# Graph transformer layer and four-hop attention: written orders for first periods, a split MLP tail, five more idle products

## The chip, the cores and the metric

The kernel runs on one core of a Trainium2 chip. The metric is the device time of one execution in microseconds (us), less is better. The engines: TensorE (PE) does matrix products and transposes, VectorE (DVE), ScalarE (ACT) and GpSimd (POOL) work on tiles, SyncE (SP) starts transfers. Each engine takes its instructions in the order in which they are written and meets the others through semaphores.

## What is computed

64 graphs of 128 nodes with 256 features go through a graph-transformer layer (attention under an adjacency mask, then an MLP), and the result through an attention whose probabilities are applied four times. Cut to what matters:

```python
nx = _ln(x, ln1_g, ln1_b)
q, k, v = nx @ wq + bq, nx @ wk + bk, nx @ wv + bv          # 8 heads of 32
scores = einsum('bhqd,bhkd->bhqk', q, k) / np.sqrt(HD) + where(adj > 0, 0.1 * adj * adj, -inf)
x1 = x + (softmax(scores) @ v) @ wo + bo
x = x1 + gelu(_ln(x1, ln2_g, ln2_b) @ w1 + b1) @ w2 + b2
q, k, v = x @ Wq.T + bq, x @ Wk.T + bk, x @ Wv.T + bv
pros = softmax(where(adj == 0, -16384.0, q @ k.T))
z = z_init = v
for _ in range(4):
    z = 0.9 * pros @ z + 0.1 * z_init
out = _ln(x + z) * gamma + beta
```

## The kernel before

The graphs go in 16 groups of four; a group is two pairs of graphs. Three phases follow each other, each a block of instruction lists, one list for each engine: `attention_phase`, `mlp_phase` and `hop_phase`. All groups pass one phase before the next begins, and `x` stays in the SBUF tile `acts`. Matrix products with weights are made from parts in fp32r: the operand and the weight are split in a high and a low part (`split_low_half`, `split_weight_parts`), and three products are summed.

**Attention** is pipelined over periods `t`, in which parts of the groups t-1 to t+3 are mixed. For a group g: `norm_stats` and `normalise` (DVE; the root on POOL, `root`), `project` chunks 0 and 1 (four transposes each into banks 4 and 5; ACT copies them as the high half, DVE makes the low half), chunks 2 to 5 (q and k, six 512-column products each, copied by ACT), 6 and 7 (v, twelve 256-column products each, copied by `values` on DVE). `scores(g, pair)` fills banks 0 to 3. Then eight slots or rounds (two heads of both graphs of a pair): `mask_round` (DVE), `exponentials` (ACT), `invert_sums` (DVE), `normalise_round` (POOL). Eight units follow: `transpose_probs` (PE, needs the POOL products of its pair and the mask rounds that read the bank it overwrites), `copy_probs` (ACT), `weigh` (PE), `take_attention` (DVE, after every second `weigh`, and the next one waits for it), `output` (PE), `add_output` (DVE). `mask(g, step)` on POOL makes the mask from the adjacency. SP's `load(g + 2)` waits for `residual(g)`, `mask(g, 4)` and `normalise(g)`, since the tiles are two deep. `keep_busy(n)` (L550) issues n products whose results nobody reads. `fold_mlp_shift` (L502) makes the folded MLP bias from one-column products, read on DVE at L983.

**The MLP** (`group`, L1103) does for each group eight up chunks (six 512-column products each) and eight down chunks (twelve 256-column products each), the down chunk m - 2 behind the up chunk m, then the transposes for the next group and the last two down chunks. For the last group those transposes are `hop_transpose`, the first two chunks of the hop phase. ACT applies gelu, DVE splits the hidden tile (ring of four). `mlp_add_down` adds the sum in banks 6 and 7 to `acts`.

**The hops** have the same projections, scores, rounds and units, with `keep_round` (a product with the mask) ahead of each `mask_round`; then for each pair four times `forward` (PE), `copy_hop` (ACT), `back` (PE), `take_hop` (DVE), in banks 6 and 7. `z_parts` and `residual` (POOL) prepare what is added. PERIODS (L1292) runs the loops from t = -2, and hand-written lists end the phase. `mask(g)` on POOL writes `fill` and `keep`. `project(g + 1, 0)` needs `values(g, 0)`, and `project(g + 1, 1)` needs `values(g, 1)`, as they share banks.

## Time and profile before

| | us |
|---|---|
| median of 3 runs | 1212.04 (1211.72 to 1212.66) |
| profiled execution, time | 1212.52 |
| profiled execution, span from first to last instruction | 1210.7 |
| PE busy in the span | 1181.6 (98%) |
| DVE busy | 1001.9 (83%) |
| ACT busy | 815.8 (67%) |
| POOL busy | 638.0 (53%) |
| mean granted PE clock | 0.991 |

Attention takes about the first 380 us, the MLP lasts to about 753 us and the hops to the end. A share of busy time over the whole span says little, as the stages differ: read it by stretches. PEclk is the granted clock of TensorE as a share of its upper level, 2.4 GHz; 0.50 is the lower level, 1.2 GHz. In a list by time, a bracket at the end of a line is the idle time of the engine in front of it and what ended it. Ends of matrix instructions are modelled and overlap, so their cadence is read from starts.

### The profile page before, as it was taken

How to read it: one execution, taken by the hardware profiler on the slowest of the kernel's cores; microseconds unless marked ns; L12 is line 12 of the kernel's file. 1: busy time of each engine (PE TensorE's matmuls, PEld its weight loads, DVE VectorE, ACT ScalarE, POOL GpSimd, SP SyncE). 2: the span in 40 equal slices, each digit the busy share in tenths (PEclk: the TensorE clock that was granted, in tenths of full speed). 3: DMA queues.
4: the chain of work that ended last, by engine and by line, in shares of the span. 5: the costliest groups of instructions: out<-in, count | busy, mean ns of one | idle time of the engine just before them, and what ended most of it. 6: DMA issues, size and time to landing. Idle time of an engine off the chain costs nothing. (4 is left out here: it accounts for less than half of the span.)

```text
span 1210.7 us, 36979 instructions
## 1 busy us (share of the span) xinstructions
PE 1181.6 (98%) x13418; PEld 1026.5 (85%) x13418; DVE 1001.9 (83%) x3878; ACT 815.8 (67%) x2791; POOL 638.0 (53%) x553
## 2 busy tenths in 40 slices
PE   8999999999999999999999999899999999999986
PEld 8778888787887999999999999688888888888875
DVE  7899989988887767767766774689999999999997
ACT  3799899898986222222222222788998898889984
POOL 6787878878764111211211130457766666667673
PEclk9899999999999999999999999899999999999999
DMA  5110010110001000000000000000100010000001
GB/s 183 50 54 28 28 54 28 47 35 28 28 2 38 8 0 0 0 0 0 0 0 0 0 2 8 10 11 28 37 29 29 28 46 29 29 29 28 29 20 46
DMA packets 15324, 31.79 MB, mean 26 GB/s; under 512 B 1600, under 2 KB 4672, under 8 KB 15168
## 3 DMA queue, kind: packets, MB, share of 16 engines
q1 hardware_dynamic: 12480, 25.96, 6.5%
q10 hardware_dynamic: 2688, 3.81, 0.9%
q8 instruction: 90, 1.47, 0.5%
q14 instruction: 66, 0.54, 0.2%
HBM read 21.38 MB, written 8.39 MB: 25 GB/s over the span
## 5 line engine op out<-in xcount | busy, mean ns | idle before, releaser
L1132 ACT ACTIVATE hid<-bank,b_folded 128x512 f32<-128x512 f32 x128 | 87.9, 689 | 242.0 <-PE bank L186 242.0
L1361 POOL TENSOR_TENSOR h_probs<-h_probs,shares 128x512 f32<-128x512 f32 x128 | 132.6, 1041 | 168.7 <-DVE shares L1864 168.4
L708 ACT ACTIVATE probs<-probs,least 128x128 f32<-128x128 f32 x512 | 198.2, 395 | 14.6 <-DVE least L812 12.3
L1697 ACT ACTIVATE h_probs<-h_probs,h_least 128x128 f32<-128x128 f32 x512 | 198.1, 396 | 4.0 <-DVE h_least L1852 3.7
L397 POOL TENSOR_TENSOR probs<-probs,a_shares 128x512 f32<-128x512 f32 x128 | 131.4, 1040 | 75.5 <-DVE a_shares L839 73.2
L1163 DVE CAST hid_hi<-hid 128x512 fp32r<-128x512 f32 x128 | 84.5, 660 | 75.4 <-ACT hid L1132 71.7
L1097 PE MATMUL bank<-w_hi,hid_hi 128*128 128x256 f32 x512 | 145.7, 285 | 0.0
L1097 PE MATMUL bank<-w_hi,hid_lo 128*128 128x256 f32 x512 | 144.8, 283 | 0.0
L1097 PE MATMUL bank<-w_lo,hid_hi 128*128 128x256 f32 x512 | 144.8, 283 | 0.0
L159 POOL TENSOR_SCALAR var_eps<-moments 128x4 f32<-128x4 f32 x16 | 3.6, 228 | 235.3 <-DVE moments L154 235.3
L1852 DVE CUSTOM_DVE_ANT_0 h_probs<-bank,fill 128x128 f32<-128x128 f32 x512 | 117.5, 285 | 9.8 <-DVE bank L1838 3.5
L812 DVE CUSTOM_DVE_ANT_0 probs<-bank,bias 128x128 f32<-128x128 f32 x512 | 116.2, 283 | 10.1 <-PE bank L247 5.9
L1488 PE MATMUL bank<-h_probsT,z 128*32 128x128 f32 x3968 | 122.3, 274 | 1.9 <-DVE z L1878 1.9
L1488 PEld LDWEIGHTS bank<-h_probsT,z 128*32 128x32 f32 x3968 | 104.2, 110 | 12.1 <-issue 4.9
L186 PE MATMUL bank<-xnT_hi,w_hi 128*128 128x512 f32 x256 | 101.1, 395 | 0.0
L1097 PEld LDWEIGHTS bank<-w_hi,hid_hi 128*128 128x128 f32 x512 | 97.8, 191 | 3.9
L1097 PEld LDWEIGHTS bank<-w_lo,hid_hi 128*128 128x128 f32 x512 | 97.8, 191 | 3.5
L186 PE MATMUL bank<-xnT_hi,w_lo 128*128 128x512 f32 x256 | 100.8, 394 | 0.0
L1697 ACT ACTIVATION_READ_ACCUMULATOR h_probs<-h_probs,h_least 128x1 f32 x512 | 100.4, 196 | 0.0
L186 PE MATMUL bank<-xnT_lo,w_hi 128*128 128x512 f32 x256 | 99.6, 389 | 0.0
L708 ACT ACTIVATION_READ_ACCUMULATOR probs<-probs,least 128x1 f32 x512 | 99.5, 194 | 0.0
L1097 PEld LDWEIGHTS bank<-w_hi,hid_lo 128*128 128x128 f32 x512 | 97.8, 191 | 0.0
(154 smaller groups left out, 3522.8 us busy)
## 6 DMA issues: line engine op xcount, KB each, us to landing
xin<-x_in SPq DMA_DIRECT2D x16, 512.0 KB, 3.7
out<-y SPq DMA_DIRECT2D x31, 256.0 KB, 2.0
adj_sb<-adj_in SPq DMA_DIRECT2D x16, 256.0 KB, 3.9
h_adj_sb<-adj_in SPq DMA_DIRECT2D x16, 256.0 KB, 3.1
acts<-w ACTq DMA_DIRECT2D x2, 1024.0 KB, 12.2
rows<-vec_rows ACTq DMA_DIRECT2D x1, 640.0 KB, 7.6
acts<-wq ACTq DMA_DIRECT2D x1, 256.0 KB, 4.7
acts<-wk ACTq DMA_DIRECT2D x1, 256.0 KB, 5.0
```

The costliest lines, as they stand in the source:

```text
L159: nc.gpsimd.tensor_scalar(var_eps[:, :], moments[:, :, 1], EPS, None, ALU.add)\
L186: last = nc.tensor.matmul(to[:, :], w[:, k, m * 128:(m + 1) * 128], a[:, k, :], start=(n == 0), stop=(n == len(todo) - 1))
L397: nc.gpsimd.tensor_tensor(part, part, shares[slot % 2][:, :, :].unsqueeze(3) .broadcast_to([128, PAIR, KH, N]), ALU.mult).then_inc(normali ...
L708: last = nc.scalar.activation(probs[pair][:, j, h, :], probs[pair][:, j, h, :], ACT.Exp, scale=-1.0, bias=least[pair][:, j, h:h + 1], accu ...
L812: last = nc.vector.tensor_tensor_reduce(out=probs[pair][:, j, h, :], in0=score_bank[r][:, (2 * j + half) * N:(2 * j + half + 1) * N], in1= ...
L1097: last = nc.tensor.matmul(acc[j // 2][:, (j % 2) * F:(j % 2 + 1) * F], a[:, j * N:(j + 1) * N], w[:, m, :], start=(m == 0 and n == 0 and j ...
L1132: nc.scalar.activation(hid[m % RING][:, :], (bank[m % RING] if of is None else of)[:, :], ACT.Gelu, bias=b1_folded[:, m:m + 1]).then_inc(g ...
L1163: nc.vector.tensor_copy(hid_hi[r][:, :], hid[r][:, :]).then_inc(hid_hi_ready, 1)
L1361: nc.gpsimd.tensor_tensor(part, part, shares[slot % 2][:, :, :].unsqueeze(3) .broadcast_to([128, PAIR, KH, N]), ALU.mult).then_inc(normali ...
L1488: product = nc.tensor.matmul(to[D * c:D * (c + 1), (2 * j + half) * N:(2 * j + half + 1) * N], z_[:, j, h * D:(h + 1) * D], probsT[pair][: ...
L1697: last = nc.scalar.activation(probs[pair][:, j, h, :], probs[pair][:, j, h, :], ACT.Exp, scale=-1.0, bias=least[pair][:, j * H + h:j * H + ...
L1852: last = nc.vector.tensor_tensor_reduce(out=probs[pair][:, j, h, :], in0=score_bank[r][:, q * N:(q + 1) * N], in1=fill[g % 2][:, PAIR * pa ...
```

## The change

- Five more `keep_busy` products ahead of the first transposes.
- `fold_mlp_shift(0)` and `(1)` on PE are moved, the first between `project(1, 0)` and `project(1, 1)`, the second behind `project(1, 3)`.
- DVE's periods -1 and 0 of attention become a written list. `norm_stats(3)` moves to period 1, and each piece of the split of the MLP weights to one period later.
- POOL makes `root(2)` and `mask(2, 0)` later in its period 1.
- The last MLP group does its ups 6 and 7 without downs between, downs 4 and 5 behind `hop_transpose`, and downs 6 and 7 inside the hop phase. `mlp_add_down` of that group moves into DVE's hop list. The tile `h_probs0` gets another place, clear of `w2`.
- The first periods of the hops, t = -2 to 1, become written lists on PE, ACT, DVE and POOL; the loops start at t = 2. POOL makes both first masks at once.

The diff, cut, indentation shortened; the rest of the hop lists has the same pieces as the loops had, in a changed order:

```diff
             normalise_round(t - 1, 3)
-        if 2 <= t + 1 < GROUPS:
+        if 3 <= t + 1 < GROUPS:
             root(t + 1)
         if t + 1 == GROUPS:
             mlp_root(pool, 0)
         if 1 <= t < GROUPS:
             mask(t, 4)
-        if 1 <= t + 1 < GROUPS:
+        if 1 <= t + 1 < GROUPS and t != 1:
             mask(t + 1, 0)
         if 0 <= t - 1 < GROUPS:
             normalise_round(t - 1, 4)
+        if t == 1:
+            root(2)
         if 0 <= t - 1 < GROUPS:
             normalise_round(t - 1, 5)
+        if t == 1:
+            mask(2, 0)
         if 0 <= t - 1 < GROUPS:
...
     pe.wait_ge(consts_ready, 2)
     keep_busy(11)
     fold_norm_shift(("wq",))
-    keep_busy(9)
+    keep_busy(14)
...
+        if t == 0:
+            fold_mlp_shift(0)
         if 0 <= t - 1 < GROUPS:
             transpose_probs(t - 1, 5)
...
-        if t == 0:
-            fold_mlp_shift(0)
         if 0 <= t < GROUPS:
             scores(t, 1)
-        if t == 0:
-            fold_mlp_shift(1)
         if 0 <= t - 1 < GROUPS:
             weigh(t - 1, 6)
...
+        if t == 0:
+            fold_mlp_shift(1)
         if 0 <= t < GROUPS:
             transpose_probs(t, 0)
...
+    def fold_mlp_bias():
+        dve.wait_ge(fold_ready, 2)
+        nc.vector.tensor_tensor(b1_folded[:, :], wo_bank[:, 0:MC], cols[:, COLS["b1"]], ALU.add)\
+            .then_inc(b1_ready, 1)
+
...
-    for t in range(-1, GROUPS):
-        if t == 0:
-            values(0, 0)
+    mask_round(0, 0)
+    mask_round(0, 1)
+    values(0, 0)
+    mask_round(0, 2)
+    values(0, 1)
+    mask_round(0, 3)
+    invert_sums(0, 0)
+    split_low_half(dve, 1, 0, hi_ready, lo_ready)
+    invert_sums(0, 1)
+    split_low_half(dve, 1, 1, hi_ready, lo_ready)
+    fold_output_bias()
+    invert_sums(0, 2)
+    residual(0)
+    mask_round(0, 4)
+    invert_sums(0, 3)
+    mask_round(0, 5)
+    mask_round(0, 6)
+    mask_round(0, 7)
+    invert_sums(0, 4)
+    fold_mlp_bias()
+    norm_stats(2)
+    residual(1)
+    invert_sums(0, 5)
+    split_weight_parts("wo")
+    take_attention(0, 0)
+    invert_sums(0, 6)
+    normalise(2)
+    invert_sums(0, 7)
+    mask_round(1, 0)
+    values(1, 0)
+    mask_round(1, 1)
+
+    for t in range(1, GROUPS):
         if 0 <= t < GROUPS:
             values(t, 1)
         if 0 <= t < GROUPS:
...
-            fold_output_bias()
-            residual(0)
         if 0 <= t - 2 < GROUPS:
             add_output(t - 2, 1)
-        if 0 <= t - 1 < KH + MC:
-            split_mlp_low(t - 1)
+        if 0 <= t - 2 < KH + MC:
+            split_mlp_low(t - 2)
         if 0 <= t < GROUPS:
             invert_sums(t, 0)
         if 1 <= t + 1 < GROUPS:
             split_low_half(dve, t + 1, 0, hi_ready, lo_ready)
...
-            split_mlp_high(t)
+        if 0 <= t - 1 < KH + MC:
+            split_mlp_high(t - 1)
         if 0 <= t < GROUPS:
             invert_sums(t, 1)
         if 0 <= t - 1 < GROUPS:
...
             split_low_half(dve, 0, 1, m_hi_ready, m_lo_ready)
-        if t == 0:
-            split_weight_parts("wo")
-            norm_stats(2)
+        if t == 1:
+            norm_stats(3)
         if 0 <= t < GROUPS:
             invert_sums(t, 2)
         if 0 <= t < GROUPS:
             mask_round(t, 4)
-        if t == 0:
-            dve.wait_ge(fold_ready, 2)
-            nc.vector.tensor_tensor(b1_folded[:, :], wo_bank[:, 0:MC], cols[:, COLS["b1"]],
-                                    ALU.add).then_inc(b1_ready, 1)
         if 0 <= t - 1 < GROUPS:
             add_output(t - 1, 0)
...
     def group(g, prev, nxt):
         for m in range(MC):
             up_chunk(g, m)
-            if m >= 2:
+            if m >= 2 and (nxt or m < MC - 2):
                 down_chunk(g, m - 2)
         if nxt:
             mlp_transpose(pe, g + 1)
@@ -1111,7 +1144,7 @@
             pe.wait_ge(x2_added, 2)
             for half in range(KH):
                 hop_transpose(half)
-        for m in (MC - 2, MC - 1):
+        for m in ((MC - 2, MC - 1) if nxt else (MC - 4, MC - 3)):
             down_chunk(g, m)

...
-probs = [sb(s, f"h_probs{i}", [128, PAIR, H, N]) for i in range(2)]
+probs_behind = sb(s, "h_probs1", [128, PAIR, H, N])
+sb(s, "under_w2", [128, PAIR, H, N])
...
+probs = [sb(s, "h_probs0", [128, PAIR, H, N]), probs_behind]
...
+
+PERIODS = range(2, GROUPS - 1)
...
+
+    mask(0)
+    mask(1)
+    normalise_round(0, 0)
+    normalise_round(0, 1)
+    normalise_round(0, 2)
+    normalise_round(0, 3)
+    normalise_round(0, 4)
+    normalise_round(0, 5)
+    z_parts(0)
+    normalise_round(0, 6)
+    normalise_round(0, 7)
+    normalise_round(1, 0)

...
+    down_chunk = mlp_end["down_chunk"]
+    project(0, 2)
+    project(0, 3)
+    project(0, 4)
+    project(0, 5)
+    scores(0, 0)
+    project(0, 6)
+    down_chunk(GROUPS - 1, MC - 2)
+    project(0, 7)
+    project(1, 0)
+    project(1, 1)
+    down_chunk(GROUPS - 1, MC - 1)
+    scores(0, 1)
+    project(1, 2)
+    project(1, 3)
+    transpose_probs(0, 0)
+    project(1, 4)
+    transpose_probs(0, 1)
+    transpose_probs(0, 2)
+    project(1, 5)
+    transpose_probs(0, 3)
+    project(1, 6)
+    scores(1, 0)
+    forward(0, 0, 0)
+    project(1, 7)
+    back(0, 0, 0)
+    project(2, 0)
+    project(2, 1)
+    transpose_probs(0, 4)
+    forward(0, 0, 1)
+    transpose_probs(0, 5)
+    project(2, 2)
+    back(0, 0, 1)
+    transpose_probs(0, 6)
...
         nc.scalar.activation(zT[1][:, j, :], one_bank[j][:, 0:F], ACT.Copy, scale=1.0 - ALPHA)\
             .then_inc(one_copied[j], 1)

+    project(0, 2)
+    project(0, 3)
+    project(0, 4)
+    project(0, 5)
+    exponentials(0, 0)
+    exponentials(0, 1)
+    project(1, 0)
+    project(1, 1)
+    exponentials(0, 2)
+    exponentials(0, 3)
+    project(1, 2)
+    exponentials(0, 4)
+    project(1, 3)
+    copy_probs(0, 0)
+    exponentials(0, 5)
+    copy_probs(0, 1)
+    project(1, 4)
+    copy_probs(0, 2)
+    project(1, 5)
+    copy_probs(0, 3)
+    exponentials(0, 6)
+    exponentials(0, 7)
...
             out=y[last % 2][1][:, j, :], in0=y[last % 2][1][:, j, :], scalar=rstd[:, PAIR + j:PAIR + j + 1],
             in1=row("beta"), op0=ALU.mult, op1=ALU.add).then_inc(one_ready[j], 1)

+    keep_round(0, 0)
+    keep_round(0, 1)
+    mask_round(0, 0)
+    keep_round(0, 2)
+    mask_round(0, 1)
+    values(0, 0)
+    keep_round(0, 3)
+    values(0, 1)
+    mask_round(0, 2)
+    invert_sums(0, 0)
+    mask_round(0, 3)
+    split_low_half(dve, 1, 0, hi_ready, lo_ready)
+    invert_sums(0, 1)
+    split_low_half(dve, 1, 1, hi_ready, lo_ready)
+    invert_sums(0, 2)
+    keep_round(0, 4)
+    mask_round(0, 4)
+    invert_sums(0, 3)
+    keep_round(0, 5)
+    keep_round(0, 6)
+    mask_round(0, 5)
+    mask_round(0, 6)
+    keep_round(0, 7)
+    invert_sums(0, 4)
+    mask_round(0, 7)
+    invert_sums(0, 5)
     mlp_add_down(dve, GROUPS - 1)
+    values(1, 0)
+    keep_round(1, 0)
+    invert_sums(0, 6)
+    mask_round(1, 0)
+    keep_round(1, 1)
...
```

## Rows read from the trace of the kernel before

**Rows 1.** By stretch: length, busy us of PE, PEld, DVE, ACT, POOL, then PEclk
```profile
0.00:84.00 84.00, 77.55 (x715) 65.70 (x716) 70.08 (x318) 54.48 (x205) 60.02 (x56) 0.94 0.27 94
84.00:744.00 660.00, 658.22 (x5607) 572.19 (x5606) 511.53 (x1823) 370.76 (x1204) 289.84 (x242) 1.00 0.05 17
744.00:800.00 56.00, 49.26 (x494) 41.45 (x493) 33.59 (x154) 37.10 (x128) 22.37 (x17) 0.94 0.02 6
800.00:1160.00 360.00, 359.35 (x5872) 317.28 (x5873) 345.39 (x1434) 322.59 (x1152) 240.95 (x213) 1.00 0.09 30
1160.00:1211.00 51.00, 37.24 (x740) 29.92 (x739) 41.27 (x152) 30.89 (x106) 24.80 (x28) 0.96 0.09 33
```

**Rows 2.** The same columns, finer stretches of the start and the passage
```profile
24.30:29.00 4.70, 4.35 (x62) 3.98 (x60) 4.45 (x21) 2.77 (x12) 2.07 (x2) 1.00 0.01 3
29.00:35.80 6.80, 6.80 (x25) 5.93 (x25) 6.23 (x27) 3.67 (x18) 2.57 (x3) 0.50 0.37 116
35.80:49.40 13.60, 11.27 (x120) 8.91 (x118) 11.00 (x61) 11.30 (x46) 10.34 (x10) 1.00 0.19 60
49.40:52.90 3.50, 2.92 (x14) 2.93 (x15) 3.47 (x24) 2.48 (x13) 3.25 (x3) 0.51 0.00 0
...
760.10:767.80 7.70, 3.90 (x54) 3.32 (x53) 6.44 (x25) 4.21 (x16) 0.00 (x0) 0.90 0.01 2
767.80:773.20 5.40, 5.40 (x14) 3.80 (x14) 2.47 (x19) 3.19 (x15) 4.82 (x3) 0.51 0.00 0
773.20:798.50 25.30, 22.36 (x321) 18.59 (x320) 18.09 (x95) 22.38 (x89) 16.08 (x13) 1.00 0.05 12
```

**Rows 3.** TensorE in time: start, us, line, xcount [idle before <-releaser]
```profile
6.87 2.25 PE L555 MATMUL bank<-ident 128*128 128x128 f32 x18
10.40 1.09 PE L218 MATMUL bank<-ident,xn 128*128 128x128 f32 x8 [1.27 <-DVE xn L796]
...
25.76 1.84 PE L510 MATMUL bank<-cols,acts 128*128 128x1 f32 x16
...
28.63 3.26 PE L510 MATMUL bank<-cols,acts 128*128 128x1 f32 x16
...
49.98 1.12 PE L485 MATMUL bank<-ident,probs 128*128 128x128 f32 x4 [1.97 <-POOL probs L397]
```

**Rows 4.** VectorE in time, first period of attention
```profile
44.51 1.41 DVE L783 BATCH_NORM_STATS2 stats<-xin 128x6 f32<-128x256 f32 x4 [2.42 <-DMA xin<-x_in]
...
48.63 0.17 DVE L839 RECIPROCAL a_shares<-sums 128x4 f32<-128x4 f32 x1
```

**Rows 5.** The page's groups: busy us, mean ns, idle before
```profile
L1361 POOL TENSOR_TENSOR h_probs<-h_probs,shares 128x512 f32<-128x512 f32 x128 | 132.6, 1041 | 168.7 <-DVE shares L1864 168.4
...
L1697 ACT ACTIVATE h_probs<-h_probs,h_least 128x128 f32<-128x128 f32 x512 | 198.1, 396 | 4.0 <-DVE h_least L1852 3.7
...
L1852 DVE CUSTOM_DVE_ANT_0 h_probs<-bank,fill 128x128 f32<-128x128 f32 x512 | 117.5, 285 | 9.8 <-DVE bank L1838 3.5
```

**Rows 6.** TensorE in time, end of MLP and first hop periods
```profile
749.38 1.04 PE L218 MATMUL bank<-ident,acts 128*128 128x128 f32 x8
...
753.13 0.40 PE L225 MATMUL bank<-xnT_hi,wq_hi 128*128 128x512 f32 x1
...
758.59 0.28 PE L234 MATMUL bank<-wv_hi,xnT_hi 128*128 128x256 f32 x1
...
760.12 1.17 PE L247 MATMUL bank<-h_kT,h_qT 32*128 32x128 f32 x32
...
765.74 0.63 PE L218 MATMUL bank<-ident,acts 128*128 128x128 f32 x4 [2.39 <-DVE z L1827]
```

**Rows 7.** ScalarE in time: copy of `project(0,5)`
```profile
758.79 0.69 ACT L1686 ACTIVATE h_kT<-bank,cols 128x512 f32<-128x512 f32 x1 [0.67 <-PE bank L225]
```

**Rows 8.** VectorE in time: first `keep_round`, and `values(0,1)`
```profile
761.43 0.70 DVE L1838 TENSOR_TENSOR bank<-bank,keep 128x512 f32<-128x512 f32 x1 [0.51 <-PE bank L247]
...
764.91 0.69 DVE L1827 TENSOR_TENSOR z<-bank,rows 128x512 f32<-128x512 f32 x1
```

107 lines of the change are left out of this document (104 added, 3 removed).

## Prediction

> **What bounds the kernel now.** I read the busy time of the engines by long stretches first. TensorE (PE) is the bound: in 84 to 744 us it is busy 658.22 of 660, in 800 to 1160 us 359.35 of 360 [rows 1]. The next engine is VectorE (DVE), 345.39 of 360 in the hop part, so there it has some 4% of slack and no more. Three places are left where PE loses time: the first 84 us (6.45 us not busy, clock 0.94), the passage from the MLP to the hops (744 to 800 us: 6.74 us not busy, clock 0.94) and the end after 1160 us [rows 1]. The change touches the first two. What it wins there is kept, since the stretches behind them are PE running without a gap.
>
> I then took the finer stretches [rows 2]. A loss is a wait, or time at the lower clock level (1.2 instead of 2.4 GHz), which costs about half of itself. **Start**, 24.3 to 52.9 us: waits of 0.35 + 2.33 + 0.58 = 3.26 us; low clock 6.8 us x 0.50 = 3.4 and 2.92 x 0.49 = 1.4. Together 8.1 us. **Passage**, 760.1 to 798.5 us: waits 3.80 + 2.94 = 6.74 us; low clock 5.4 x 0.49 = 2.65. Together 9.4 us. So no more than 17.5 us can be had here; the sum asks how much of it the new orders give back.
>
> **Idle products.** Five more calls of `keep_busy` are ten more matrix instructions (nine calls show as 18) at 2.25/18 = 0.125 us, 1.25 us. PE waits 1.27 us just there for `xn` from DVE, and the transposes start at 10.40 whatever PE does [rows 3]. Gain nothing, cost nothing; if each took 0.13 us it would cost 0.03. The clock shows no fall there now, so nothing is won by it either.
>
> **First period of attention.** Three edits. (1) `norm_stats(3)` leaves period 0. Before, DVE stood at it 2.42 us for the transfer of x(3), up to 44.51, and only then came `take_attention(0,0)` and the last `invert_sums` at 48.63 [rows 4]; PE waited 1.97 us for the POOL product that this releases, and `transpose_probs(0,4)` began at 49.98 [rows 3]. (2) The second mask rounds move ahead of `fold_output_bias` and `residual(0)`, and the splits of `wo` behind the masks. (3) The one-column products of `fold_mlp_shift` go between `project(1,0)` and `project(1,1)`, and behind `project(1,3)`; in 25.76 to 31.8 they stood in two blocks round `scores(0,1)` [rows 3].
>
> I walked the new order from 24.3 us, each step at its length in the trace: a v or q/k chunk 1.4 to 1.5 us, transposes 0.45, a block of fold products 1.8 [rows 3], scores 1.1, a mask round 0.86, the exponentials of a round 1.55, a POOL product 1.04 [rows 5]. `project(1,0)` 24.3, folds 24.8, `project(1,1)` 26.6, `scores(0,1)` 27.0 to 28.1; then PE waits for the low half that hangs on `project(1,1)`: copy on ScalarE (ACT) to 27.9, split on DVE to 28.5, so 0.5 us is lost here (a wait that takes the place of the old 0.35). `project(1,2)` and `(1,3)` to 31.4, folds to 33.2, four units with `project(1,4)`, `(1,5)` to 38.2, `project(1,6)`, `scores(1,0)`, `project(1,7)` to 42.6. DVE meanwhile: `residual(0)` comes two mask and split steps later, so the load of x(2), for which SP waits on it, goes about 2 us later and `norm_stats(2)` stands some 0.7 us, up to 35.1; the masks are ahead of it and nobody waits. `take_attention(0,0)` at 40.3, `normalise(2)` to 43.2, `invert_sums(0,7)` 43.3, its POOL product to 44.4. `transpose_probs(0,4)` at 44.5: PE waits 1.0 us there, and some 1.1 us more in short waits up to 50 us because DVE, not PE, paces the units 5 to 7. `output(0,0)` at 49.8, then 0.3 us in the next units. Waits 2.9 us in all against 3.26: the gain is not there but in the clock, and in the second low stretch, which followed the long wait. `norm_stats(3)` (1.41 us and its aggregate [rows 4]) is paid in period 1 in front of `invert_sums(1,2)`; the weight pieces that move a period later take about 1 us away from there, and I find 0.3 us of it on PE (counted above).
>
> Of the clock: before 29.0 us PE had done four transposes, sixteen one-column products, 32 score products and the first of the next sixteen, recorded busy 4.35 of 4.70 us, and the clock fell [rows 2, 3]. The new order up to 29 us is much the same with four more transposes and 0.5 us of waiting. I take it that the clock falls there again, but that full products follow at once, so that it comes back as it did after 49.4 (3.5 us at the low level [rows 2]), not after 6.8: cost 1.7 us. After: 2.9 + 1.7 = 4.6 against 8.1, **gain 3.5 us**. Ends: 5.2 without a fall, 1.8 if it stays down as long as before.
>
> **Passage from MLP to hops.** Before, PE does the last up and down chunks, `scores(0,0)` at 760.12, and then runs dry: DVE has `keep_round`, `mask_round` and `values(0,1)` in front of the transposes of group 1 (PE resumes at 765.74 after 2.39 us, then waits for the low half, and the clock has fallen) [rows 2, 6]. The change takes down chunks 4 and 5 out from between the last ups and lays them behind the transposes, and lays 6 and 7 behind `scores(0,0)` and behind `project(1,1)`, work for just this hole; `project(0,6)` goes behind the scores too. Let u = 0 be the end of the last up. Before, two down chunks stood between there and the transposes at 749.38; a down chunk has the twelve 256-column products of a v chunk, 1.43 us and with its hand-over 1.53 (758.59 to 760.12), so u = 0 is 749.38 - 2.9 = 746.5 [rows 6]. Transposes and two downs take 3.75 us, four q/k chunks 5.46 (753.13 to 758.59) [rows 6]: u = 9.2. New wait: `scores(0,0)` now stands right behind `project(0,5)` and needs its copy, which ACT begins 0.20 us after the chunk and holds 0.69 [rows 6, 7]; 0.95 us lost. Scores 10.2 to 11.3, `project(0,6)`, down 6, `project(0,7)` to 15.8. DVE starts `keep` 1.3 us after the scores start [rows 6, 8], so 11.5; two keeps, mask, keep, mask, `values(0,0)` to 15.6 (0.6 to 0.7 for a keep or `values`, 4 x 0.23 for a mask round [rows 5, 8]): no wait for `project(1,0)`. `values(0,1)` at 16.8, `project(1,1)` waits 0.65. Down 7 to 18.9; `mask_round(0,3)` is through at 18.6, `scores(0,1)` runs to 20.0. Low halves at 19.8: 0.1. From here ACT works without a pause: exponentials 2 and 3 to 21.1, q copy, exponentials 4, and so on at 4 x 0.387 = 1.55 a round [rows 5]. PE waits 0.3 for the fourth POOL product before `transpose_probs(0,0)` (22.9), 0.1 to 0.2 for each of `project(1,6)`, `scores(1,0)` (30.4) and `back(0,0,0)` (33.3), 0.3 for `project(2,2)` (36.4). `mlp_add_down` sits on DVE at 26.5 to 27.7; behind it are `values(1,0)` and `keep_round(1,0)`, whose inputs come at 29.3 and 30.6, and `forward(0,0,0)`, which needs it, comes at 30.4: free. `mask(1)` on POOL is done in the MLP, where POOL idles. Waits 0.95 + 0.65 + 1.4 = 3.0, taken as 3.4 since my steps leave out some handovers; no single one is near the 2.4 us after which the clock fell before, so no low stretch. 9.4 - 3.4 = **gain 6.0 us** (4.5 to 7).
>
> **Sum.** The profiled execution has a span of 1210.7 us and a time of 1212.5, 0.5 above the median of 1212.04. 1210.7 - 3.5 - 6.0 = 1201.2 for the span; from the median 1212.0 - 9.5 = **1202.5 us**. The moved tile `h_probs0` and the rest of the hop orders I cost at nothing: the lists join the loop at period 2 with the same work done, and DVE then stands to PE as before.
>
> **Rivals.** (a) *No fall at the start.* The moved products keep the clock up at 29 us. It saves 1.7 us: **1200.8**. For it: the one-column blocks are now apart, with full products between. Against it: it fell before in nearly the same work with PE recorded busy [rows 2]. The Trainium skill ("TensorE: Matmul & The Clock Gate", What's actually happening) says that the chip sets this clock "based on how busy the PE has been recently". By that rule nothing but a 0.5 us wait speaks for a fall, and the time would be this rival's; the fall at 29.0 in a busy stretch does not agree with it. (b) *The holes only move.* DVE or ACT is later than walked, PE waits 2.4 us or more at `project(1,1)` or `transpose_probs(0,0)`, and the clock falls again for 5.4 us: 1 + 2.65 us back, **1206**. Against it: my longest wait there is 0.95. (c) *Nothing is left*, within 2.4 us of before: only if the DVE slack of 4% in the hops is used up by DVE entering them later, which would make DVE the bound for the whole part; but DVE starts its masks 3.4 us earlier against the MLP's end (u = 11.5 against 761.43 [rows 8]). **1211**. (d) *Slower.* ACT in the passage: between u = 18 and 33 it is full, with the copies that free PE's banks queued behind exponentials. Each us by which it falls behind is a us of PE. It has to lose more than 12 us on these 15 for the sum to turn; with 14: **1216**.
>
> **Chances.** Forecast 0.50, (a) 0.25, (b) 0.19, (c) 0.04, (d) 0.02. Less than 0.2% (2.4 us) is what a measurement of this kernel can't tell from no change. Forecast, (a) and (b) are all faster: 0.94, same 0.04, slower 0.02. The range takes in (a) with a passage that gains 7, 1199.5, and (b) with a short extra wait, 1206.8.
>
> **What would show it.** Right: `transpose_probs(0,4)` of attention at 44 to 46.5 us; one low stretch of some 3.5 us near 29 and none near 50; `scores(0,0)` of the hops 3.4 us earlier by the passage and 3.5 by the start, at 753.2; no low stretch and under 4 us of waits in the 40 us behind it; the stretches from there on as full as before. Wrong: a low clock in the passage, DVE waiting for x(2) past 36 us, or PE not full after 800 us, which would say that DVE or ACT has become the bound.

## The result and the profile after

The changed kernel takes **1202.27 us** (median of 5 runs, 1201.83 to 1204.19), the kernel before on the same chip 1212.66 us (1211.72 to 1214.18). The ratio is 0.9919, 95% interval 0.9904 to 0.9933: 8 to 12 us faster. The forecast was 1202.5. The total is right; its two terms were off in opposite directions. Against a median before of 1212.04 the forecast was a gain of 9.5 us, and measured are 10.4 between the medians and 10.2 between the two profiled spans.

The profiled execution of the changed kernel has a time of 1202.33 us and a span of 1200.5, against 1210.7. These are the long stretches again, with the columns of rows 1:

```profile
0.00:84.00 84.00, 77.16 (x741) 64.70 (x742) 71.15 (x335) 57.25 (x216) 62.71 (x58) 1.00 0.27 94
84.00:744.00 660.00, 657.89 (x5600) 571.70 (x5600) 511.45 (x1808) 369.11 (x1194) 290.06 (x242) 1.00 0.05 17
744.00:800.00 56.00, 54.47 (x626) 47.46 (x628) 40.19 (x186) 45.15 (x159) 24.91 (x19) 1.00 0.02 7
800.00:1160.00 360.00, 357.78 (x5903) 315.36 (x5896) 347.11 (x1443) 321.69 (x1148) 245.37 (x215) 1.00 0.09 30
```

Against [rows 1] the granted clock of the first 84 us went from 0.94 to 1.00, while PE's busy time there hardly moved (77.55 to 77.16 us). So the start has as much waiting as before, and no low clock. In the passage, 744 to 800 us, the clock went from 0.94 to 1.00 and the time not busy from 6.74 to 1.53 us. The stretches behind both are as full as they were: the 357.78 of 360 us, where it was 359.35, hold a wait of 1.2 us for VectorE and 0.3 us for ScalarE near the end of the hops. They stand at 1150 to 1160 us now and stood at 1160 to 1170 us before; PE is busy 8.49 of 10 us there in both.

To see *where* the 10.2 us of span come from I compare the starts of the same work in both traces: PE issues 64 blocks of scores (two for each group of attention, then two for each group of the hops), and the start of a block before minus its start after is the **lead** of the changed kernel at that place. It is a running sum, so a loss shows as a fall.

| block of scores, its start before | forecast lead | lead after |
|---|---|---|
| attention, first at 20.23 us | 0 | -0.4 |
| attention, `scores(1,1)`, 56.64 | 3.5 | 4.7 |
| attention, group 4, 112.72 | 3.5 | 2.4 |
| attention, last at 363.46 | 3.5 | 2.3 |
| hops, `scores(0,0)`, 760.12 | 6.9 | 5.7 |
| hops, group 4 and all behind it | 9.5 | 10.2 |

Three readings. The start won 4.7 us by 52 us, 1.2 more than forecast. Then 2.4 of them were lost again by 110 us, in periods where I had expected nothing to happen. The passage won 7.9 us (2.3 to 10.2), not 6.0; of these 3.4 were there at `scores(0,0)`, as forecast. The first transfer of x came 0.4 us later in this execution (VectorE starts on it at 4.84 us, before at 4.45), which is in all its leads.

**Start.** PE of the changed kernel, in order of time (start, us, line, xcount [idle before <- releaser]):

```profile
25.15 1.84 PE L516 MATMUL bank<-cols,acts 128*128 128x1 f32 x16
...
28.90 0.50 PE L227 MATMUL bank<-xnT_hi,wq_hi 128*128 128x512 f32 x1 [0.31 <-DVE xnT_lo L206]
...
31.76 1.84 PE L516 MATMUL bank<-cols,acts 128*128 128x1 f32 x16
...
45.12 0.66 PE L491 MATMUL bank<-ident,probs 128*128 128x128 f32 x4 [1.35 <-POOL probs L399]
...
51.91 1.17 PE L249 MATMUL bank<-kT,qT 32*128 32x128 f32 x32
...
57.79 0.66 PE L491 MATMUL bank<-ident,probs 128*128 128x128 f32 x4 [0.81 <-POOL probs L399]
```

The sixteen one-column products of `fold_mlp_shift` (L516) take 1.84 us in both places, at the full clock; in 24 to 53 us the granted clock is 1.00 throughout, where [rows 2] had two low stretches. The waits sum to 2.3 us (0.31 at `project(1,2)`, 1.35 at `transpose_probs(0,4)`, the rest short). The last line is the first of those that wear the lead off: PE waits 0.81 us for a POOL product, `transpose_probs(1,0)`.

**Passage.** The same view:

```profile
754.38 1.17 PE L249 MATMUL bank<-h_kT,h_qT 32*128 32x128 f32 x32 [0.78 <-ACT h_kT L1794]
...
760.01 0.63 PE L220 MATMUL bank<-ident,acts 128*128 128x128 f32 x4
761.20 0.63 PE L220 MATMUL bank<-ident,acts 128*128 128x128 f32 x4 [0.57 <-DVE z L1994]
...
763.18 1.17 PE L249 MATMUL bank<-h_kT,h_qT 32*128 32x128 f32 x32
...
767.51 0.66 PE L1530 MATMUL bank<-ident,h_probs 128*128 128x128 f32 x4 [0.18 <-POOL h_probs L1399]
```

`scores(0,0)` waits 0.78 us for the copy on ScalarE. `project(1,0)` (L220 at 760.01) doesn't wait, `project(1,1)` waits 0.57 us for VectorE, both as walked. 0.18 us at `transpose_probs(0,0)`, and that is all: 1.53 us in 56, against 6.74 before.

### The profile page after: what moved, and what is told of

The parts are those of the page before. It is cut to its first block and busy times, and to the rows that moved or that the text cites. A ratio compares the mean times of both kernels' runs of the same rounds, so it can differ in the third digit from the quotient of the medians.

```text
span 1200.5 us, 37000 instructions
## 1 busy us (share of the span) xinstructions
PE 1175.8 (98%) x13428; PEld 1021.4 (85%) x13428; DVE 1001.4 (83%) x3878; ACT 816.2 (68%) x2791; POOL 639.0 (53%) x553
## 5 line engine op out<-in xcount | busy, mean ns | idle before, releaser
L1539 PEld LDWEIGHTS bank<-h_probsT,z 128*32 128x32 f32 x3968 | 104.1, 110 | 12.3 <-issue 4.9
L2005 DVE TENSOR_TENSOR bank<-bank,keep 128x512 f32<-128x512 f32 x128 | 87.4, 686 | 12.6 <-PE bank L249 12.3
```

The source lines that it names most:

```text
L1539: product = nc.tensor.matmul(to[D * c:D * (c + 1), (2 * j + half) * N:(2 * j + half + 1) * N], z_[:, j, h * D:(h + 1) * D], probsT[pair][: ...
L2005: nc.vector.tensor_tensor(score_bank[r][:, :].rearrange("p (j h n) -> p j h n", j=PAIR, h=KH), score_bank[r][:, :].rearrange("p (j h n) -> ...
```

## The experiments

Leads are those of the profiled execution, taken as above; the kernel before took 1212.9, 1212.7, 1213.7 and 1212.6 us beside the four groups of kernels that ran together. Nothing of the computation is left out in any of them, with one exception that is named. The intervals of the ratios are 0.15 to 0.27% wide on either side, 2 to 3 us, so most differences between two of the changed kernels are smaller than they can tell: there the traces decide.

### Each half alone

`start_only` has the attention part of the change with the old MLP and hop part, `passage_only` the reverse (its diff is the other half of the change).

> Attention part of the change alone (idle products, moved fold products, VectorE's written list, POOL's moved steps); MLP and hops as before. Theory A, from the starts of the score groups in the two traces: the lead over the kernel before is 4.7 us at 52 us, is worn down to 2.4 us by the fifth period and stays there: about 2.3 us faster, 1210.3, with no low-clock stretch in the first 60 us and a lead of 2.4 us at 300 us. Rival B, the forecast's own split: 3.5 us or more, 1209.1 or less. Rival C: the parts are not independent (clock), and the low stretch at 29 us is there again: under 1 us.

> Passage part alone (down chunks 4 to 7 moved, written hop lists, other place of one tile); attention as before. Theory A: 7.9 us faster, 1204.7, PE's waits between 756 and 800 us under 2 us and no low clock there; the start loses as much as in the kernel before. Rival B, the forecast's split: 6.0 us, 1206.6, with waits of 3.4 us.

| kernel | us (range) | ratio, interval | lead 56.64 | 112.72 | 363.46 | end |
|---|---|---|---|---|---|---|
| both (`after_again`) | 1202.36 (1202.27 to 1202.57) | 0.9918, 0.9902 to 0.9935 | 5.0 | 2.7 | 2.2 | 10.2 |
| `start_only` | 1210.40 (1207.97 to 1213.35) | 0.9971, 0.9955 to 0.9986 | 5.2 | 2.8 | 2.8 | 1.4 |
| `passage_only` | 1206.67 (1205.76 to 1207.73) | 0.9932, 0.9906 to 0.9959 | -1.2 | -1.2 | -1.2 | 6.7 |

The start alone shows the same rise and the same fall of the lead, as its first theory had it; its time, 2.5 us below the kernel before, agrees with it, though the interval doesn't exclude the forecast's 3.5. The passage alone gains 7.8 us by its lead (from -1.2 to 6.7), with 1.53 us of waits in 744 to 800 us and no low clock, which is theory A too. Its time is 6.2 us below the kernel before and not 7.9, near the rival's figure, since its start came out 1.2 us behind. But 2.8 + 7.8 would be 10.6 by the leads, and `start_only` ends at 1.4: it lost 1.4 us in a passage whose code is that of the kernel before. Its trace shows two low stretches there, where [rows 2] has one:

```profile
764.00:771.00 7.00, 5.98 (x24) 4.37 (x28) 3.27 (x21) 4.79 (x23) 4.82 (x3) 0.51 0.00 0
778.00:781.00 3.00, 3.00 (x15) 2.81 (x15) 0.47 (x5) 2.78 (x9) 2.73 (x3) 0.50 0.02 5
```

And `passage_only`, whose start is the old code, has a low stretch that the kernel before does not have, right after its first transposes (0.50 from 13.2 to 16.6 us), and ends its start 1.2 us behind:

```profile
12.00:17.00 5.00, 5.00 (x24) 4.43 (x24) 4.82 (x17) 0.18 (x1) 4.45 (x3) 0.66 0.97 337
```

In return the clock doesn't fall at 29 us there, as in [rows 2], but from 33.7 to 37.1 us, for half as long. So the same code falls at other places in another execution. The size of what the clock costs is not a property of the code alone, and a part that removes the chance of a fall gains a varying sum: the old passage costs 9.4 us in one execution, by the prediction's sum, and 1.4 more in another. `start_only`'s runs lie 5 us apart, `after_again`'s 0.3.

### The products that keep the clock up at 29 us

`folds_back` puts both calls of `fold_mlp_shift` where they were, round `scores(0,1)`, in the changed kernel:

```diff
@@ pe, t loop
                         if 1 <= t + 1 < GROUPS:
                             project(t + 1, 0)
-                        if t == 0:
-                            fold_mlp_shift(0)
...
                             output(t - 1, 0)
+                        if t == 0:
+                            fold_mlp_shift(0)
                         if 0 <= t < GROUPS:
                             scores(t, 1)
+                        if t == 0:
+                            fold_mlp_shift(1)
...
-                        if t == 0:
-                            fold_mlp_shift(1)
                         if 0 <= t < GROUPS:
                             transpose_probs(t, 0)
```

> The changed kernel with the one-column products of the folded MLP bias at their old places, on either side of the second score group of group 0, and all else new. Theory A: their place makes the clock fall at 29 us: a low stretch of 3.5 to 6.8 us is back between 28 and 40 us, and the lead at 52 us falls from 4.7 to 1.5 to 3 us. Rival B: the clock fell for another reason and stays up: the lead at 52 us changes by under 0.5 us. In the total part of a loss at 52 us is given back, as VectorE paces the next periods: 0 to 1.5 us slower than the changed kernel in either case.

Measured: 1207.31 us (1204.61 to 1209.68), ratio 0.9933 (0.9907 to 0.9959): by the medians **5.0 us slower** than the changed kernel, and 3.9 slower than `idle9` below, which ran beside it. All five runs are above all nine of the changed kernel (1201.83 to 1204.19), but the interval of the ratio overlaps that of `after_again` (0.9902 to 0.9935): slower is clear, by how much is not. The profiled execution, the longest of its runs, has the clock at its lower level for over 13 us (second view: PE in time):

```profile
28.00:41.00 13.00, 13.00 (x72) 11.49 (x72) 6.28 (x42) 5.28 (x25) 6.21 (x5) 0.50 0.20 62
```

```profile
25.35 0.63 PE L220 MATMUL bank<-ident,xn 128*128 128x128 f32 x4 [0.54 <-DVE v L830]
26.70 0.66 PE L220 MATMUL bank<-ident,xn 128*128 128x128 f32 x4 [0.72 <-DVE v L830]
27.19 2.97 PE L516 MATMUL bank<-cols,acts 128*128 128x1 f32 x16
30.09 2.10 PE L249 MATMUL bank<-kT,qT 32*128 32x128 f32 x32
32.11 3.57 PE L516 MATMUL bank<-cols,acts 128*128 128x1 f32 x16
```

The block of sixteen takes 2.97 us, the score block 2.10 instead of 1.17, and the lead at 56.64 is -2.5 instead of 4.7. With the blocks at their old places the clock fell in each of three traces: at 29.0 us before, at 27.7 here, at 33.7 in `passage_only`. With the new places (25.15 and 31.76 above) it did not fall there in any of eleven: in ten the granted clock from 15 to 56 us is 1.00, and in `stats3_back` it falls at 47 us, behind two long waits. So the place of the blocks decides it, and that is the largest single effect in the start. What in the place does it is not shown. It is not the second block that follows too soon: here the clock is low from 27.7 us, half a us into the first block, and the second starts at 32.11. Ahead of the fall stand two waits, 0.54 and 0.72 us, with four transposes behind each; in the changed kernel the first block fills that place, and PE doesn't wait from the first scores at 20.6 us until 28.6. Both differ at once, and no run keeps one and changes the other. The direction is what was expected of the run; the low stretch is twice as long as the upper end that was expected, and the time, by the medians, over three times.

### Idle products

`idle9` has `keep_busy(9)` again in place of `keep_busy(14)`.

> The changed kernel with nine instead of fourteen idle products ahead of the first transposes. Theory A: they fill a wait and nothing else: same time within 0.5 us, clock 1.00 through the first 60 us, an idle stretch of 1.3 us before the transposes is back. Rival: they are what keeps the clock up at 29 us or earlier; then a low stretch appears in the first 60 us and the time is 1.7 to 3.4 us longer.

Measured: 1203.45 us (1202.78 to 1205.17), ratio 0.9905 (0.9879 to 0.9932). The median is 1.1 us over that of `after_again`, the ratio is not above it, so the times show neither a difference nor the expected equality within 0.5 us. In the trace the lead is 1.1 us short already at the first scores, and from there it runs as in the changed kernel (3.7 at 56.64, 8.9 at the end). The number of products is not the reason for that. These are PE's first instructions, here and in `downs_back` (below), which has the fourteen:

```profile
6.42 1.71 PE L544 MATMUL bank<-cols,acts 128*128 128x1 f32 x8
7.99 3.72 PE L561 MATMUL bank<-ident 128*128 128x128 f32 x18
11.55 1.04 PE L220 MATMUL bank<-ident,xn 128*128 128x128 f32 x8
```

```profile
6.42 1.71 PE L544 MATMUL bank<-cols,acts 128*128 128x1 f32 x8
7.99 4.82 PE L561 MATMUL bank<-ident 128*128 128x128 f32 x28
12.65 1.04 PE L220 MATMUL bank<-ident,xn 128*128 128x128 f32 x8
```

In both the eight products ahead take 1.71 us (1.02 in the changed kernel) and each idle product 0.17 to 0.21 us instead of the 0.12 of the changed kernel, 28 in 3.37 us. PE began at the slow pace in these two executions, though the granted clock reads 1.00 there. PE is then the last to come to the first transposes, not `xn` from DVE: at 11.55 us with nine calls, at 12.65 with fourteen. At the full pace they start at 10.40 with nine calls (`passage_only`) and at 10.43 with fourteen (`after_again`; 10.79 in the changed kernel's first trace, whose x came late). So the five calls gain nothing at the full pace, and at the slow one they cost some 1.1 us (12.65 less 11.55, two single executions). The step "gain nothing, cost nothing" held in the execution that was profiled, and is too kind by that much in others. One rival to it stays open: the clock fell at 13.2 us in one of the three traces with nine calls (`passage_only`, behind a wait of 0.91 us that the five calls fill) and in none of the eleven with fourteen. One fall in three is too few to tell whether they prevent it.

### What wears the lead off in the second period

`stats3_back` puts `norm_stats(3)` back into period 0, and with it `normalise(2)` ahead of `take_attention(0, 0)`, the order of the kernel before:

```diff
@@ dve
                     split_weight_parts("wo")
+                    normalise(2)
+                    norm_stats(3)
                     take_attention(0, 0)
                     invert_sums(0, 6)
-                    normalise(2)
                     invert_sums(0, 7)
...
-                        if t == 1:
-                            norm_stats(3)
```

> The changed kernel with norm_stats(3) back in period 0, behind normalise(2) and ahead of take_attention(0,0). Theory D (VectorE's work in period 1 wears the lead down): the lead at 52 us is only 3.0 to 3.7 us, since take_attention(0,0) comes some 3 us later, but it falls by less than 1 us after that; total equal to the changed kernel or up to 0.8 us less. Rival E: the lead falls by 2.4 us all the same, and the total is 1 to 1.7 us more. The forecast's reason for the gain (VectorE standing at norm_stats(3)) asks for a lead at 52 us at least 1 us smaller.

`pieces_later` moves every piece of the MLP weights' split one more period back:

```diff
@@ dve, t loop
-                        if 0 <= t - 2 < KH + MC:
-                            split_mlp_low(t - 2)
+                        if 0 <= t - 3 < KH + MC:
+                            split_mlp_low(t - 3)
...
-                        if 0 <= t - 1 < KH + MC:
-                            split_mlp_high(t - 1)
+                        if 0 <= t - 2 < KH + MC:
+                            split_mlp_high(t - 2)
```

> The changed kernel with every split piece of the MLP weights one more period later (first piece in period 2). Theory D: the lead of 4.7 us at 52 us is worn down to 2.4 by 110 us because VectorE has more work in period 1 (norm_stats(3) and the first piece) than the wait it was rid of; with the piece gone from period 1 the lead at 110 us is 3.3 to 4.5 us, and the total 1 to 2 us less than the changed kernel. Rival E: the wearing down belongs to the order of the loop (the periods settle at their own pace whatever period 1 holds): lead at 110 us 2.4 as before, total the same within 0.4 us.

> The changed kernel as it is, run beside the next three so that they can be compared on one chip: 0.991 to 0.993 of the kernel before, no low clock before 1150 us in most executions.

`after_again`, the changed kernel itself beside these two, is in the first table above: its time and its leads came again within 0.1 and 0.3 us.

`stats3_back`: 1202.84 us (1201.03 to 1204.84). Leads 2.8 at 56.64, 2.0 at 112.72, 1.5 at 363.46. The waits of PE before 54 us, and the stretch in which the clock is low again:

```profile
PE bank L504 <- DVE attT_lo L877: 2.0, 1, 2.0
PE bank L491 <- POOL probs L399: 1.5, 1, 1.5
```

```profile
46.00:50.00 4.00, 3.11 (x16) 3.11 (x17) 3.97 (x27) 3.82 (x19) 3.72 (x4) 0.65 0.01 2
```

VectorE in front of `take_attention(0,0)`:

```profile
39.56 2.46 DVE L802 TENSOR_SCALAR xn<-xin,moments,rstd 128x256 f32<-128x256 f32 x4 [0.93 <-POOL rstd L367]
41.95 1.39 DVE L789 BATCH_NORM_STATS2 stats<-xin 128x6 f32<-128x256 f32 x4
...
43.78 0.39 DVE L874 CAST attT_hi<-bank 128x256 fp32r<-128x256 f32 x1
```

The long wait is back, a short fall behind it, and the lead at 52 us is 2.2 us smaller. But there is less to lose afterwards: the end is 0.7 us behind the changed kernel's, and the medians differ by 0.5, inside their spread. `take_attention(0,0)` starts at 43.78 us, where it is 40.53 in the changed kernel. No transfer is waited for here: VectorE has 2.46 us of `normalise(2)` and 1.8 of `norm_stats(3)` with its aggregate in front of it. So the two moves together win 2.2 us in the first period and give 1.4 to 1.5 of them back in the second; how the 2.2 divide between them was not tried.

`pieces_later`: **1200.74 us** (1200.27 to 1202.77), ratio 0.9910 (0.9893 to 0.9927). The lead stays: 5.2 at 56.64, 4.8 at 112.72, 4.3 at 363.46, 12.3 at the end. PE's waits from 52 to 110 us in the changed kernel, and from 50 to 110 in this one:

```profile
PE bank L504 <- DVE attT_lo L877: 1.3, 2, 1.0
PE bank L491 <- POOL probs L399: 0.8, 1, 0.8
```

```profile
PE bank L504 <- DVE attT_lo L877: 0.7, 1, 0.7
```

Once more on another chip, with the pieces two periods later beside it (`pieces_last`: the same two conditions with t - 4 and t - 3):

> The kernel with the pieces one period later once more, beside the kernel before on this chip. If the gain of 1.6 us over the changed kernel is real, it is 1200.2 to 1201.2 again with a lead of 4.0 or more at 200 us; if it was the luck of one batch (the changed kernel's runs lay 1202.3 to 1202.6), it comes out at 1202.

> Changed kernel with all pieces of the MLP weights' split two periods of attention later than there (high halves from period 3, low halves from period 4). One period later gave 1200.7 us: the lead over the kernel before at the start of the second attention period was kept, and 0.9 us of it was still lost between 56 and 170 us. Theory P (the rest of the loss is again the first piece, now standing in period 2): with period 2 free of pieces too, the lead of 5.2 us at 52 us is still 5.0 or more at 110 us and 4.8 or more at 200 us; time 1200.0 to 1200.5. Theory Q (the pieces cost nothing on TensorE from the second period on; the 0.9 us is a chain of other work that was always near its limit in these periods): the lead at 200 us is again 4.3 and the time 1200.7 within 0.4.

`pieces_later_again`: 1200.86 us (1200.29 to 1202.56), ratio 0.9896 (0.9881 to 0.9912), leads 4.9, 4.5, 3.6 and 11.6. `pieces_last`: 1200.91 us (1200.07 to 1201.22), leads 4.9, 5.4, 3.7 and 11.6. Its period 2 is free of pieces, and the lead even grows to 5.4 there (the kernel before has two pieces in it); it is still 5.4 at 122.72 us, and 1.6 us go between there and 156 us. VectorE's first pieces in `pieces_last`:

```profile
93.61 0.75 DVE L858 TENSOR_SCALAR w_hi<-acts,cols 128x1024 fp32r<-128x1024 f32 x1
...
115.00 1.27 DVE L864 SCALAR_TENSOR_TENSOR w_lo<-acts,cols,w_hi 128x1024 fp32r<-128x1024 f32 x1
```

The first high half, alone in its period, costs nothing. PE waits for VectorE, 0.66 us, only at 119.16, in the period in which a low half (115.00) and a high half (116.86) stand together, and 0.55 us a period later; in `pieces_later` these waits stand at 97.06 and 119.43, one period earlier. So neither theory is right as written: the loss moves with the pieces, as P says, though not with the first one; it isn't avoided, and the time is Q's. (In `pieces_last` the last low half of w2 is made after `residual(13)` has written over the raw weight, so its product isn't the layer's; it serves for its time alone.) One period later is the best kernel tried: 1.6 us below the changed kernel beside it by the medians (1200.74 and 1202.36), 2.1 by the lead at the end, and again 1200.86 where only the kernel before stood beside it. Seven of its nine runs are at 1200.27 to 1200.98, the other two at 1202.56 and 1202.77; the intervals of the ratios overlap with that of `after_again`.

### Why one piece costs so much

The piece is one VectorE instruction, `w_hi`, 128x1024. In the changed kernel it is the first line here; the second fence is POOL at that time:

```profile
50.07 1.61 DVE L858 TENSOR_SCALAR w_hi<-acts,cols 128x1024 fp32r<-128x1024 f32 x1
51.60 0.17 DVE L845 RECIPROCAL a_shares<-sums 128x4 f32<-128x4 f32 x1
...
54.89 0.15 DVE L845 RECIPROCAL a_shares<-sums 128x4 f32<-128x4 f32 x1
```

```profile
50.09 1.04 POOL L399 TENSOR_TENSOR probs<-probs,a_shares 128x512 f32<-128x512 f32 x1
```

And the same instruction in the kernel before, with its POOL neighbour:

```profile
52.62 1.28 DVE L858 SCALAR_TENSOR_TENSOR w_lo<-acts,cols,w_hi 128x1024 fp32r<-128x1024 f32 x1
...
54.56 0.74 DVE L852 TENSOR_SCALAR w_hi<-acts,cols 128x1024 fp32r<-128x1024 f32 x1
```

```profile
52.93 2.84 POOL L385 TENSOR_SCALAR bias<-adj_sb 128x512 f32<-128x512 int32 x1 [0.19 <-POOL edge L381]
```

In `pieces_later` the piece meets the same mask without a low half ahead of it:

```profile
71.77 0.74 DVE L858 TENSOR_SCALAR w_hi<-acts,cols 128x1024 fp32r<-128x1024 f32 x1
```

```profile
70.84 2.14 POOL L387 TENSOR_SCALAR bias<-adj_sb 128x512 f32<-128x512 int32 x1 [0.20 <-POOL edge L383]
```

Beside a POOL product it takes 1.61 us. 1.61 is the product's 1.04 and 0.57 more; it ends 0.55 us behind the product's end. Beside the POOL mask it takes 0.74. The mask, 1.93 elsewhere, takes 2.84 where `w_lo` runs into it as well, and 2.14 beside `w_hi` alone, so of the 0.91 us that it grows some 0.2 come with `w_hi`. The Trainium skill ("SBUF — State Buffer", SBUF: two separate sides) says that VectorE and GpSimd share one pair of ports as an "exclusive lock, not a bandwidth split": one of the two holds it for its whole instruction and the other fully blocks, for a VectorE instruction in a mode that uses both ports, or for one with two inputs in SBUF against a GpSimd instruction that reads SBUF. The lines with the product agree with it, though no row shows in which mode `w_hi` runs. Those with the mask do not as they stand: `w_hi` runs its 0.74 us inside a mask of 2.14 us, and neither stood to the other's end. `piece_clear` tests the reading for the product by moving this one instruction:

```diff
@@ dve, t loop
-                        if 0 <= t - 1 < KH + MC:
+                        if t != 1 and 0 <= t - 1 < KH + MC:
                             split_mlp_high(t - 1)
...
                         if t == 1:
                             norm_stats(3)
+                            split_mlp_high(0)
```

> Changed kernel with one instruction moved, in the second attention period (t = 1) only: the high half of the first MLP weight piece goes from between the two splits of the low halves to behind norm_stats(3). In the changed kernel that piece took 1.61 us (50.07 to 51.68) while the POOL product beside it ran from 50.09 to 51.13; in the kernel before the same instruction took 0.74 us beside another POOL operation that took 2.84 us instead of its 1.93. Theory T (VectorE and POOL shut each other out here: the 1.61 is 0.55 us of work behind the 1.04 us of the product): at the new place, near 53.5 us, POOL has nothing to do until the next inversion, so the piece takes 0.75 us or less, the next inversion comes some 0.9 us earlier, the lead over the kernel before at the start of the fifth attention period (112.7 us) is 3.1 or more instead of 2.4 to 2.7, and the time 1201.3 to 1202.0. Theory U (the length has another cause, or TensorE doesn't hang on it): the piece still takes 1.2 us or more, or the lead stays within 2.4 to 2.8; time 1202.1 to 1202.7.

Measured: 1201.65 us (1200.39 to 1204.32), ratio 0.9910 (0.9893 to 0.9927). VectorE, and PE's waits from 52 to 110 us:

```profile
53.36 0.72 DVE L858 TENSOR_SCALAR w_hi<-acts,cols 128x1024 fp32r<-128x1024 f32 x1
54.00 0.17 DVE L845 RECIPROCAL a_shares<-sums 128x4 f32<-128x4 f32 x1
```

```profile
PE bank L504 <- DVE attT_lo L877: 1.3, 2, 1.0
PE bank L491 <- POOL probs L399: 0.2, 1, 0.2
```

0.72 us, and the inversion behind `norm_stats(3)` comes at 54.00 instead of 54.89. PE's wait for the POOL product shrinks from 0.8 to 0.2 us, and the lead at 112.72 is 3.1 us (2.4 and 2.7 in the two executions of the changed kernel). That part of Theory T is shown. It is a small part of the loss: from 56.64 to 112.72 us the lead falls by 1.9 us instead of 2.3 (`after_again`), and the 1.05 us wait at the next period stays. That the median is 0.6 to 0.7 us lower agrees, but the runs of the two overlap, so the times alone don't show it.

### The passage taken apart

`downs_back` lets only the last two down chunks go late, at their old places; the written orders of the hops stay:

```diff
@@ pe, mlp group
-                            if m >= 2 and (nxt or m < MC - 2):
+                            if m >= 2:
                                 down_chunk(g, m - 2)
...
-                        for m in ((MC - 2, MC - 1) if nxt else (MC - 4, MC - 3)):
+                        for m in (MC - 2, MC - 1):
                             down_chunk(g, m)
@@ pe, hops
                     project(0, 6)
-                    down_chunk(GROUPS - 1, MC - 2)
                     project(0, 7)
                     project(1, 0)
                     project(1, 1)
-                    down_chunk(GROUPS - 1, MC - 1)
                     scores(0, 1)
```

> The changed kernel with down chunks 4 to 7 of the last group at their old places, all orders else new. Theory F: they fill a hole in TensorE's work behind the first score group; without them it waits 2.5 to 3 us more between 755 and 765 us, time 2.5 to 3 us more than the changed kernel, and if the clock falls in that hole 5 to 6 us more. Rival G: the written lists alone close the hole, and the time is within 1 us of the changed kernel.

Measured: 1207.15 us (1205.01 to 1208.84), ratio 0.9954 (0.9936 to 0.9971), 4.8 us over `after_again` beside it, which is more than the 2.5 to 3 of the expectation. By the trace 2.2 of them have nothing to do with the passage. Its passage gains 5.3 us (lead 0.0 to 5.4; it began 2.2 us late, by the slow first products above), 2.6 less than the changed kernel's. The waits of PE from 744 to 800 us:

```profile
PE bank L220 <- DVE z L1992: 2.0, 2, 1.4
PE bank L249 <- DVE h_least L2017: 1.0, 1, 1.0
PE bank L249 <- ACT h_kT L1792: 0.8, 1, 0.8
```

3.8 us in all against 1.5. The chunks fill a hole of 2.3 us. The other 5.3 come with the written orders, in which the clock does not fall either (1.00 here too); which lines of them bring how much was not tried.

`v_first` has `project(0,6)` ahead of `scores(0,0)`, so that the scores don't wait:

```diff
@@ pe, hops
                     project(0, 5)
-                    scores(0, 0)
                     project(0, 6)
+                    scores(0, 0)
                     down_chunk(GROUPS - 1, MC - 2)
```

> Changed kernel with project(0,6) ahead of the first scores of the hops instead of behind them. The prediction's step: scores(0,0) directly behind project(0,5) waits for the copy of it on ScalarE (0.95 us forecast, 0.78 us in the trace after). Theory R (that wait is a true loss but the scores are also early, and everything on VectorE hangs on them): the wait of 0.78 goes, the scores start 0.65 us later (a v chunk of 1.43 less 0.78), the masks behind them too, and a wait for VectorE or ScalarE of 0.5 to 0.8 us comes behind project(1,1) or scores(0,1): lead at the end 9.5 to 10.3, time 1202.3 to 1203.0. Theory S (VectorE has room at this place): the 0.78 us is won whole: 1201.6, lead at the end 11.0.

Measured: 1203.01 us (1201.26 to 1205.01), ratio 0.9914 (0.9898 to 0.9930), lead at the end 9.5. The 0.78 us are gone, and this is what came for them:

```profile
760.75 0.63 PE L220 MATMUL bank<-ident,acts 128*128 128x128 f32 x4 [1.40 <-DVE z L1994]
...
761.95 0.63 PE L220 MATMUL bank<-ident,acts 128*128 128x128 f32 x4 [0.57 <-DVE z L1994]
```

The transposes of group 1 wait 1.40 and 0.57 us for VectorE, where the changed kernel waits 0 and 0.57. The passage gains 7.4 us instead of 7.9 to 8.0. VectorE is what the hole hangs on, and it starts with the scores: without the wait of 0.78 us there is one of 1.40. The lead at the end and the new wait are theory R's, though the wait is twice as long as it had it and stands at `project(1,0)`. The runs, 1201.26 to 1205.01, spread too far for the time alone to decide against S.

## Why the prediction came out right, and where it was not

**The total, 1202.5 against 1202.3.** Right, and partly by luck: the start brings 2.3 to the end instead of 3.5 (0.4 of the difference is the late transfer of x), the passage 7.9 instead of 6.0, and the two errors nearly cancel.

**Step "the clock falls there again" (1.7 us).** Failed. The walk had the new order up to 29 us as "much the same" as the old. It isn't: with the blocks at their new places the clock stays up, and PE also doesn't wait until 28.6 us. Rival (a) had this outcome, with 0.25. `folds_back` shows the fall when the blocks go back, and its price, 3.9 to 5.0 us between medians. Rival (a)'s reason, that the blocks are now apart, is not shown: in `folds_back` the clock fell before the second block began. The lead at 52 us, 4.7 to 5.2 in all eight traces of the full new list that began at the full pace, is the 5.2 that the prediction gives as the end without a fall. The Trainium skill's sentence that was weighed there ("TensorE: Matmul & The Clock Gate", What's actually happening) gave this rival's result, and the result is what came; why the old place brings the fall, behind waits of no more than 0.35 to 0.72 us, no run here shows.

**Step "waits 2.9 us" in the first period.** Right: 2.3 us, with `transpose_probs(0,4)` at 45.12 (forecast 44 to 46.5, and 44.5 in the walk), a wait of 1.35 there (1.0), 0.31 at `project(1,2)` (0.5), `take_attention(0,0)` at 40.5 (40.3). `norm_stats(2)` starts at 34.7 us and did not stand for x(2) (0.7 forecast). By the prediction's own sum the start would have won 8.1 less 2.3, 5.8 us; the lead less the late x says 5.1. So the 8.1 was some 0.7 too high; where was not looked for.

**Step "the weight pieces that move a period later take about 1 us away from there, and I find 0.3 us of it on PE".** This is the term that was mis-sized, by 2.1 us. Before, the second period had a low half (1.28 us) and a high half (0.74) of a piece; after, one high half of 1.61. That is 0.4 us taken away, not 1, against 1.8 us of `norm_stats(3)` and its aggregate added (53.06 to 54.89). I took the piece's length from a place beside POOL's mask, where it is 0.74, and it went to one beside a POOL product. And the period has no slack on VectorE: the 1.4 us that it got more went to PE, with what followed, as 0.81, 1.05 and 0.25 us of waits between 57 and 100 us. The meeting with the product is 0.4 us of this by `piece_clear`, and all of the pieces 1.5 to 1.9 by `pieces_later` (its lead falls by 0.4 and 0.8 us to 112.72 and to 200.22, that of the changed kernel by 2.3). The sentence "what it wins there is kept, since the stretches behind them are PE running without a gap" hid it: a stretch in which PE never waits may still be one in which VectorE is just in time *for the old lead of VectorE over PE*. When PE comes 5 us earlier, VectorE has to as well.

**Passage, 6.0 us.** The order of events was right: `scores(0,0)` waits for its copy (0.95 forecast, 0.78), a second wait near `project(1,1)` (0.65 forecast, 0.57), no low clock. The 1.4 us of small waits behind it, which I summed from 0.1s to 0.3s where ScalarE seemed full, came to 0.18 us, and the 0.4 for left-out handovers to nothing. Those small terms were the excess: summed from means of a chain that runs with some room, they should have been a range from 0, not a value.

**Signs asked for.** No low stretch near 29 us (forecast: one of 3.5); none near 50, none in the passage, as said; `scores(0,0)` of the hops at 754.38, not 753.2, for the 1.2 us that the second period ate; under 4 us of waits behind it, as said; PE full behind 800 us within 2.2 us of 360.

**Rivals (b), (c), (d)** did not come. The longest wait there in any kernel with the written hop orders is 1.40 us (`downs_back` and `v_first`), and the clock from 744 to 800 us is 1.00 in all twelve of them.

## What to carry to other kernels

When a change makes the bounding engine earlier, walk the next period of the engine that feeds it too, with the work that was moved there, before calling the gain kept. Where a wait of TensorE is followed by a few transposes and one-column products, as at 27 us in `folds_back`, look at the granted clock: the low stretch there cost more than the waits, and moving the one-column products to fill the wait ended it. For the length of a VectorE instruction, look at what POOL does beside it in the row that it is taken from, and what it will do at the new place.

## What the runs showed of the hardware

- The same VectorE instruction (`w_hi`, 128x1024) took 0.72, 0.74, 1.18, 1.32 and 1.61 us at different places; with each of the last three a POOL product of 1.04 us runs beside it, and it ends 0.54 to 0.55 us after the product, whatever their starts. The 0.74 us stands inside a POOL mask, which takes 2.14 us then instead of 1.93 (`pieces_later`), and 2.84 where `w_lo` runs beside its first us too (the kernel before). The 0.72 us has no POOL instruction beside it.
- With the code of a stretch unchanged, the clock fell at other places in other executions: at 13.2 and 33.7 us in `passage_only`, where [rows 2] has one at 29.0, and twice in the passage of `start_only` where [rows 2] has one fall. In `folds_back` it stayed low for over 13 us, against 6.8 and 3.5 us in [rows 2].
- PE's first instructions ran at two paces while the granted clock read 1.00: 28 idle products in 3.37 us or in 4.82. What decides which is open; nothing was tried on it.
